# The threshold attention layer of a four-layer graph network: scores in half tiles over three banks, interleaved with exps and weighted sums

**Trace summary.** How to read it: one execution, slowest core, us unless ns; L and a number is a source line. 1 busy time by engine, 2 the same in 40 slices (tenths; PEclk the granted TensorE clock), 3 DMA queues, 4 the chain that set the end, 5 groups by cost and what they waited for, 6 DMA issues and landing times. The chain is left out here.

```text
span 475.6 us, 6395 instructions; the slowest of 8 cores (468.6 to 475.6 us)
## 1 busy us (share of the span) xinstructions
PE 416.8 (88%) x2178; PEld 314.8 (66%) x2178; DVE 368.2 (77%) x591; ACT 335.7 (71%) x522; POOL 240.9 (51%) x191
## 2 busy tenths in 40 slices
PE   6897899989979999999999999999988876893991
PEld 4545568767766787878787878788745665632650
DVE  6776969999658989899998989899747877736113
ACT  4477898899537888889898989889746842862331
POOL 3549899995016064646666665656726004451001
PEclk9667999999859999999999999999999996996997
DMA  5996200000000011011111100111000000000000
GB/s 99 281 197 127 60 2 1 0 1 0 2 0 0 24 22 24 23 24 24 22 22 24 17 11 18 24 24 23 24 1 0 1 0 2 1 0 1 0 0 22
DMA packets 14242, 13.68 MB, mean 29 GB/s; under 512 B 8642, under 2 KB 9858, under 8 KB 14210
## 3 DMA queue, kind: packets, MB, share of 16 engines
q1 hardware_dynamic: 11906, 6.99, 8.1%
q0 software_dynamic: 2304, 6.29, 5.8%
HBM read 15.08 MB, written 0.29 MB: 32 GB/s over the span
## 5 line engine op out<-in xcount | busy, mean ns | idle before, releaser
L1073 DVE TENSOR_TENSOR heads_PTl<-heads_T_ps,heads_PTh 128x512 fp32r<-128x512 f32 x128 | 83.9, 688 | 8.5 <-ACT heads_PTh L966 8.5
L1068 DVE CUSTOM_DVE_ANT_0 heads_neg<-heads_S_ps,program_mask 128x1024 f32<-128x1024 f32 x64 | 77.8, 1219 | 9.3 <-PE heads_S_ps L871 8.5
L975 ACT ACTIVATE heads_P<-heads_neg,heads_nmax 128x1024 f32<-128x1024 f32 x64 | 74.2, 1160 | 12.8 <-DVE heads_nmax L1068 10.3
L966 ACT ACTIVATE heads_PTh<-heads_T_ps 128x512 fp32r<-128x512 f32 x128 | 69.1, 590 | 13.4 <-PE heads_T_ps L883 13.3
L269 POOL TENSOR_TENSOR first_y<-first_y,first_e 128x1024 f32<-128x1024 f32 x31 | 73.4, 2393 | 4.3 <-ACT first_e L527 3.8
L871 PE MATMUL heads_S_ps<-heads_x_cols,heads_y_st 128*128 128x512 f32 x256 | 70.7, 399 | 3.3 <-DVE heads_y_st L1031 2.6
L883 PE MATMUL heads_T_ps<-program_ident,heads_P 128*128 128x128 f32 x512 | 68.4, 274 | 2.0 <-DVE heads_PTl L1073 2.0
L883 PEld LDWEIGHTS heads_T_ps<-program_ident,heads_P 128*128 128x128 f32 x512 | 59.4, 140 | 13.1 <-DVE heads_PTl L1073 5.0
L871 PEld LDWEIGHTS heads_S_ps<-heads_x_cols,heads_y_st 128*128 128x128 f32 x256 | 47.1, 188 | 18.4 <-DVE heads_y_st L1031 5.6
L894 PE MATMUL heads_O_ps<-heads_PTh,heads_x_rows 128*128 128x512 f32 x128 | 56.1, 438 | 0.3 <-DVE heads_att L1042 0.3
L1019 POOL TENSOR_TENSOR heads_cat<-heads_pos,heads_leak 128x512 f32<-128x512 f32 x14 | 18.0, 1289 | 65.6 <-ACT heads_leak L991 65.6
(11 more groups left out here) (367 smaller groups left out, 807.6 us busy)
## 6 DMA issues: line engine op xcount, KB each, us to landing
program_adjT<-in_adjT_dram POOLq DMA_DIRECT2D x8, 512.0 KB, 10.0
heads_rB<-row_dram SPq DMA_DIRECT2D x15, 256.0 KB, 3.9
program_mask<-in_adj_dram POOLq DMA_DIRECT2D x8, 256.0 KB, 19.0
program_wT<-in_WhT_dram SPq DMA_DIRECT2D x2, 256.0 KB
program_w_twice<-in_L_gnn_Wh_dram SPq DMA_DIRECT2D x2, 256.0 KB
program_x<-in_x_dram SPq DMA_DIRECT2D x1, 256.0 KB, 2.9
first_y<-in_HT_dram SPq DMA_DIRECT2D x1, 256.0 KB, 5.8
first_raw_h<-in_H_dram SPq DMA_DIRECT2D x1, 256.0 KB, 6.9
```

The lines of the kernel that those rows point to most:

```text
L966: act.activation(PTh[n % 4][:, :], t_bank(t_item(n // 8, n % 8))[:, :], ACT.Copy).then_inc(pt_hi, 1)
L975: act.activation(P[c % 2][:, i % 4, :], neg[i % 2][:, :], ACT.Exp, bias=nmax[:, i % 2, :], scale=-1.0, accum_out=den[c % 2][:, i % 4:i % 4 ...
L1068: dve.tensor_tensor_reduce(neg[i % 2][:, :], S_ps[r % 2][:, :], k.mask[:, i, :], -1.0, 3.0e38, ALU.add, ALU.min, nmax[:, i % 2, :]).then_i ...
L1073: dve.tensor_tensor(PTl[n % 4][:, :], t_bank(t_item(n // 8, n % 8))[:, :], PTh[n % 4][:, :].bitcast(F32), ALU.subtract).then_inc(pt_lo, 1)
```

**Old kernel.**

- time, median of 3 (lowest to highest): 476.99 us (476.31 to 477.93)
- the profiled execution's own time, and its span: 477.37 us, 475.6 us
- busy: PE, DVE, ACT, POOL: 416.8, 368.2, 335.7, 240.9 us
- the threshold layer: from about 396 to 436.6 us of the span
- granted clock of TensorE, mean of this core: 0.933

**Task.**

```python
def threshold_layer(x, adj, a):          # x: [8, 1024, 64], adj: [1024, 1024]
    s1, s2 = x @ a[:64, 0], x @ a[64:, 0]
    e = s1[:, :, None] + s2[:, None, :]
    e = where(e > 0, e, 0.2 * e)
    att = softmax(where(adj[None] > 0.5, e, NEG_INF), axis=2)
    return elu(einsum('bij,bjc->bic', att, x))

x = layernorm(x + graph_attention_1(x)); x = layernorm(x + heads_and_output(x))
x = layernorm(x + threshold_layer(x, adj, a))
x = layernorm(x + causal(x))
```

**Modification.** Scores are made and uplifted by half tile (unit) instead of by tile; three single banks take turns. The first eight units (half 0 of the targets) come first, and the scores of half 1 are placed between the weighted sums of half 0, their uplifts between its exps. Additions go eight to GpSimd (even units) and eight to VectorE (odd units); VectorE does four of its additions between its masked maxima. The small matmul for the means of lone nodes and the turned results move to the banks of `s2_ps`. The elu takes exp of the value itself and clamps the exp at 1, instead of clamping the value at 0 first.

```diff
--- before.py
+++ after.py
@@ -1305,26 +1305,26 @@
         att = [sb(f"att{i}", [F + 1, 512]) for i in range(2)]
         o = [sb(f"o{i}", [128, 4, F + 1]) for i in range(2)]
         rden = [sb(f"rden{i}", [128, 4]) for i in range(2)]
-        low, elow, joined = (sb(n, [128, 2, 4, F]) for n in ("low", "elow", "joined"))
+        elow, joined = (sb(n, [128, 2, 4, F]) for n in ("elow", "joined"))
         s1_ps, s2_ps, less_ps, sums = pb("s1_ps", [128, N]), pb("s2_ps", [128, N]), pb("less_ps", [128, N]), pb("sums", [128, N])
-        O_ps, sums_ps = sums[0:F + 1, :], s1_ps[:, 384:384 + F + 1]
-        z_ps = (s1_ps, sums)
-        F_ps = [s1_ps[:, 512 * c:512 * c + 4 * (F + 1)].rearrange("p (q f) -> p q f", q=4) for c in range(2)]
+        O_ps, sums_ps = sums[0:F + 1, :], s2_ps[:, 896:896 + F + 1]
+        z_ps = (s1_ps[:, HALVES[0]], s1_ps[:, HALVES[1]], sums[:, HALVES[1]])
+        F_ps = [s2_ps[:, 512 * c:512 * c + 4 * (F + 1)].rearrange("p (q f) -> p q f", q=4) for c in range(2)]
...
         norm = LayerNorm(nc, k, sb, sem, x_done)
         block = ctx.enter_context(nc.Block())
 
-        by_vector = [u for u in range(UNITS) if u >= 4 and u % 2 == 1]
+        by_vector = [u for u in range(UNITS) if u % 2 == 1]
         by_pool = [u for u in range(UNITS) if u not in by_vector]
 
         def add_up(engine, u):
             j, half = u % NT, HALVES[u // NT]
-            engine.wait_ge(up_done, j + 1)
+            engine.wait_ge(up_done, u + 1)
             engine.wait_ge(less_wide, u // NT + 1)
             return engine.tensor_tensor(P[u][:, :], up[:, j, half], (less_ps if u in by_vector else less)[:, half], ALU.add)
 
@@ -1357,15 +1357,15 @@
                 last = pe.transpose(s2_ps[:, tile(t)], s2[:, t:t + 1].broadcast_to([128, 128]), k.ident[:, :])
             last.then_inc(s2_f, 1)
 
-            def scores_of(j):
-
-                wait(pe, up_done, j - 1)
-                for n, ch in enumerate(HALVES):
-                    for t in range(4 * n, 4 * n + 4):
-                        pe.matmul(z_ps[j % 2][:, tile(t)], s1[:, t:t + 1].broadcast_to([128, 128]), k.ident[:, :],
-                                  is_transpose=True, start=(t == 4 * n), stop=False, skip_group_check=True)
-                    last = pe.matmul(z_ps[j % 2][:, ch], ident_half[:, :], k.maskT[:, j, ch], start=False, stop=True, skip_group_check=True)
-                last.then_inc(z_f, 1)
+            def scores_of(u):
+
+                wait(pe, up_done, u - 2)
+                bank, c = z_ps[u % 3], u // NT
+                for q in range(4):
+                    pe.matmul(bank[:, tile(q)], s1[:, 4 * c + q:4 * c + q + 1].broadcast_to([128, 128]), k.ident[:, :],
+                              is_transpose=True, start=(q == 0), stop=False, skip_group_check=True)
+                pe.matmul(bank, ident_half[:, :], k.maskT[:, u % NT, HALVES[c]], start=False, stop=True,
+                          skip_group_check=True).then_inc(z_f, 1)
 
             def spread(c):
                 pe.wait_ge(less_done, c + 1)
@@ -1375,27 +1375,27 @@
 
             pe.wait_ge(s1_done, 1)
             pe.wait_ge(ident_set, 1)
-            for j in range(6):
-                scores_of(j)
+            for u in range(NT):
+                scores_of(u)
             spread(0)
-            for j in range(6, NT):
-                scores_of(j)
-            pe.wait_ge(up_done, NT)
+            scores_of(NT)
+            pe.wait_ge(copied, 1)
             for u in range(UNITS):
-                if u == 1:
-                    spread(1)
-                if u == 2:
+                j, c = u % NT, u // NT
+                if u == NT:
+                    pe.wait_ge(maxed, NT)
                     pe.wait_ge(folded, 3)
                     pe.matmul(sums_ps, ones[:, :], total[:, 6, :], start=True, stop=True).then_inc(sums_f, 1)
-                j, c = u % NT, u // NT
-                pe.wait_ge(copied, 1)
                 pe.wait_ge(e_done, u + 1)
-                if u == NT:
+                pe.matmul(O_ps[:, HALVES[c]], values[:, j, :], P[u][:, :], start=(j == 0), stop=(j == NT - 1)).then_inc(av_done, 1)
+                if u < NT - 1:
+                    scores_of(NT + 1 + u)
+                if u == 3:
+                    spread(1)
+                if u in (NT + 4, UNITS - 1):
+
+                    c = 0 if u < UNITS - 1 else 1
                     pe.wait_ge(means_done, 1)
-                pe.matmul(O_ps[:, HALVES[c]], values[:, j, :], P[u][:, :], start=(j == 0), stop=(j == NT - 1)).then_inc(av_done, 1)
-                if u in (NT + 4, UNITS - 1):
-
-                    c = 0 if u < UNITS - 1 else 1
                     pe.wait_ge(att_done, c + 1)
                     for q in range(4):
                         last = pe.transpose(F_ps[c][:, q, :], att[c][:, tile(q)], k.ident[0:F + 1, 0:F + 1])
@@ -1403,9 +1403,9 @@
 
         @block.scalar
         def _(act):
-            def uplift(j):
-                act.wait_ge(z_f, j + 1)
-                act.activation(up[:, j, :], z_ps[j % 2][:, :], ACT.Prelu, bias=s2[:, j:j + 1], alpha=SLOPE).then_inc(up_done, 1)
+            def uplift(u):
+                act.wait_ge(z_f, u + 1)
+                act.activation(up[:, u % NT, HALVES[u // NT]], z_ps[u % 3], ACT.Prelu, bias=s2[:, u % NT:u % NT + 1], alpha=SLOPE).then_inc(up_done, 1)
 
             def widen(c):
                 act.wait_ge(less_f, c + 1)
@@ -1416,16 +1416,14 @@
                 act.activation(att[c][:, :], O_ps[:, HALVES[c]], ACT.Copy).then_inc(att_done, 1)
 
             def elu(c):
-                act.wait_ge(low_done, c + 1)
-                act.activation(elow[:, c, :, :], low[:, c, :, :], ACT.Exp).then_inc(elow_done, 1)
-
-            for j in range(6):
-                uplift(j)
+                act.wait_ge(o_done, c + 1)
+                act.activation(elow[:, c, :, :], o[c][:, :, 0:F], ACT.Exp).then_inc(elow_done, 1)
+
+            for u in range(NT):
+                uplift(u)
             widen(0)
-            for j in range(6, NT):
-                uplift(j)
             for u in range(UNITS):
-                if u == 4:
+                if u == NT - 1:
                     widen(1)
                 if u == NT + 4:
                     take(0)
@@ -1434,6 +1432,8 @@
                 else:
                     act.wait_ge(t_pool, by_pool.index(u) + 1)
                 act.activation(P[u][:, :], P[u][:, :], ACT.Exp).then_inc(e_done, 1)
+                if u < NT:
+                    uplift(NT + u)
             elu(0)
             take(1)
             norm.squares(act, 0)
@@ -1473,16 +1473,15 @@
                 dve.wait_ge(r_done, c + 1)
                 dve.tensor_tensor(o[c][:, :, 0:F], o[c][:, :, 0:F], rden[c][:, :].unsqueeze(2).broadcast_to([128, 4, F]),
                                   ALU.mult).then_inc(o_done, 1)
+
+            def finish(c):
+
                 dve.wait_ge(o_done, c + 1)
-                dve.tensor_scalar(low[:, c, :, :], o[c][:, :, 0:F], 0.0, None, ALU.min).then_inc(low_done, 1)
-
-            def finish(c):
-
-                dve.wait_ge(elow_done, c + 1)
-                dve.scalar_tensor_tensor(out=joined[:, c, :, :], in0=o[c][:, :, 0:F], scalar=0.0, in1=elow[:, c, :, :], op0=ALU.max,
+                dve.scalar_tensor_tensor(out=joined[:, c, :, :], in0=o[c][:, :, 0:F], scalar=0.0, in1=norm.x[c], op0=ALU.max,
                                          op1=ALU.add).then_inc(join_done, 1)
                 dve.wait_ge(join_done, c + 1)
-                dve.scalar_tensor_tensor(out=norm.x[c], in0=joined[:, c, :, :], scalar=-1.0, in1=norm.x[c], op0=ALU.add,
+                dve.wait_ge(elow_done, c + 1)
+                dve.scalar_tensor_tensor(out=norm.x[c], in0=elow[:, c, :, :], scalar=1.0, in1=joined[:, c, :, :], op0=ALU.min,
                                          op1=ALU.add).then_inc(x_done, 1)
 
             scores(k.a2_b, 0, s2, s2_product, s2_done)
@@ -1492,12 +1491,15 @@
             for t in range(4):
                 maximum(t)
             below(0)
-            for t in range(4, NT):
-                maximum(t)
-            below(1)
+            for u, tiles in ((1, (4,)), (3, (5, 6)), (5, (7,)), (7, ())):
+                add_up(dve, u).then_inc(t_vector, 1)
+                for t in tiles:
+                    maximum(t)
+                if 7 in tiles:
+                    below(1)
             dve.tensor_scalar(lone[:, :], nmax[:, :], -0.5 * MASKED, None, ALU.is_ge).then_inc(lone_done, 1)
-            for u in by_vector:
-                if u == by_vector[2]:
+            for u in range(NT + 1, UNITS, 2):
+                if u == NT + 3:
                     dve.wait_ge(lone_done, 1)
                     dve.wait_ge(sums_f, 1)
                     dve.tensor_tensor(means[:, :, :], sums_ps.unsqueeze(1).broadcast_to([128, NT, F + 1]),
```

(38 more changed lines are left out.)

**Effect.** Change in run time: +0.34%.

The changed kernel takes 477.95 us (median of 20) against 476.55 us (20 of the kernel before): ratio 1.0034, interval 1.0021 to 1.0046. By the medians it is slower by 1.4 us, by the ratio by 0.34%. The bound of 0.3%, which parts the forecast's cases, lies inside the interval: that the kernel is slower is shown, on which side of the bound it stands is not.

What follows compares the result with a forecast made beforehand. TensorE was taken to set the pace from 400 to 436 us of the span. The terms 0.2 (hole) + 0.4 (stall) - 0.7 (tail) gave -0.1 us, so 477.0 us was predicted, between 475.7 and 478.5.

Steps and rivals of the forecast that it cites:

- the forecast's cases: Whole kernel: faster by over 0.3% (chance 0.13), within 0.3% (0.71), slower by over 0.3% (0.16).
- the likeliest case: Whole kernel: time within 0.3% of the kernel before, no change that can be measured, chance 0.71.
- the sum for the layer: Layer: 0.2 us for the moved hole, 0.4 for the second widening's stall, minus 0.7 in the tail, giving -0.1 us.
- the hole moves and stays: TensorE before the first weighted sum: hole of 1.82 us becomes about 2.3, first weighted sum near 409.3, net +0.2 us.
- a hole costs only its length: TensorE around the hole: the +0.2 us counts idle time and seven moved half tiles (4.6 us), no clock term.
- The stall at the second widening: Mixed part: widening stands between two exps, TensorE has about 0.1 us in hand per unit, so it stalls 0.4 us.
- The steady mixed part: Mixed part elsewhere: ScalarE's uplift and exp, about 1.1 us, should hide under TensorE's 1.53 us a unit.
- the case named against the forecast: Mixed part: uplift and exp round trip 0.25 us too long, seven units add 1.8 us, about 478.8 us; no chance of its own.
- The elu: VectorE tail: without the clamp saves 0.29 us and most of a 0.48 us exp wait; 0.7 us taken off in all.

**Why the prediction was right, and what its sum missed.**

The forecast was 477.0 us, between 475.7 and 478.5, with no measurable change as the likeliest case. The kernel took 477.95 us, which lies in the range, and is slower by 0.34% (0.21 to 0.46), where the likeliest case ended at 0.3%. The range held in part by luck: the sum for the layer was -0.1 us and the traces show +1.24, two terms of the sum being absent and a third too small, with unlike signs. The forecast also started from 476.99 us, a median of three; over 20 executions the kernel before took 476.55.

**Main cause.** The reordering took no idle time from TensorE. It put 7 of 16 half tiles of scores (a half tile, or unit, is 128 sources against 512 targets; units 8 to 15 belong to the second half of the targets) behind the hole (TensorE's idle time before the first weighted sum), which stayed, and left TensorE one half tile ahead of its weighted sums. In the means of eight cores: +0.43 us from the hole's place and length, +0.85 from the granted clock that fell behind it, +1.0 from two stalls, -1.03 from the elu; together +1.25, against +1.24 measured. With two more half tiles of scores in the hole, and the rest two places earlier, the kernel took 0.9939 of the time of the kernel before.

**That the hole moves and stays** was forecast, and it did. The chain from the first bound on the maxima over the spread, the widening, GpSimd's first addition and the first exp has to run before any weighted sum. The first weighted sum was put 13.3 us behind the layer's first matmul and came at 12.9 on the slowest core; the hole was put at 2.3 us and is 2.2. Its net cost, forecast as 0.2, is 0.43 in the means: the kernel before was priced from one core, and over all eight its first weighted sum comes 0.5 us earlier (17.19 against 17.69 us). The term differs between cores, from +0.2 where the clock came back late at the layer's beginning to +0.7 where it came back early (four cores of each in both kernels), and the kernel before with the new elu alone, which is the same up to there, gave 17.31 instead of 17.19, so it is known to about 0.1 us.

**That a hole costs only its length** was the step that failed. The sum had nothing for the clock. On four of eight cores the granted clock fell behind it to its lower level, and two weighted sums with two half tiles took 4.73 us instead of 3.04. With four matmuls of ones in the hole no core had the fall, the stretch from the first weighted sum to the matmul for the means was 12.4 us on all eight where the four cores had taken 14.1, and the ratio went from 1.0034 to 1.0001 (0.9981 to 1.0020). With the hole of the kernel before lengthened from 1.82 to 2.48 us all eight cores had it, and the weighted sums took 1.58 us longer (one execution). The trace of before could have suggested the question. At the layer's beginning TensorE had stood without a matmul for 5.83 us, and on core 3 the first scores, 4 us later, still ran at a granted clock of 0.50; a half tile's four transposes took 1.06 us there and 0.60 in the next (timeline, then the windows view of the first):

```profile
399.99 1.06 PE L1365 MATMUL threshold_s_ps<-program_ident,threshold_s 128*128 128x128 f32 x4
...
401.26 0.60 PE L1365 MATMUL threshold_s_ps<-program_ident,threshold_s 128*128 128x128 f32 x4
```

```profile
399.99:401.26 1.27, 1.27 (x6) 1.02 (x6) 0.92 (x1) 0.00 (x0) 0.00 (x0) 0.50 0.00 0
```

**The stall at the second widening**, forecast at 0.4 us because the widening stands between two exps where TensorE has about 0.1 us in hand, came as forecast: 0.27 us of waiting in the trace, and the weighted sum of unit 7 starts 0.43 us late. It is not tied to that place. With the widening moved to the exp of unit 4 the stall appeared at unit 5, equally long. What makes it is the margin: from the moment when TensorE goes on behind a half tile, that half tile's uplift and the exp behind it take 1.46 us to let the next weighted sum start, and TensorE with one half tile ahead has 1.52 us of work, so whatever else ScalarE does in between shows almost in full.

**The stall at unit 8** was missed. There are no more scores to fill TensorE's time behind unit 7, so its work drops from 1.52 us to a weighted sum and a small matmul, 1.04. In the changed kernel the exp of unit 8 comes late because of GpSimd's late addition; with the widening early it comes late because of the uplift before it. The two stalls together cost 1.0 us: with three half tiles ahead from the second weighted sum on, and the hole unaltered, first to last weighted sum took 19.34 us on the cores with the clock up, against 20.4.

**The steady mixed part**, where uplift and exp should hide under TensorE's work, came as forecast, and so the case named against the forecast (a round trip 0.25 us too long, 478.8 us, above the range's own end) did not come: undisturbed units took 1.51 us against 1.53 forecast, though each uplift and exp returned with less than 0.1 us to spare. Uplift and exp (`Prelu` and `Exp`) alternate 0.52 to 0.58 us from start to start, so alternating them costs nothing visible. The Trainium skill, page "ScalarE: Activation LUTs", section "Rules for kernel authors", gives about 2.7 us for every switch to a different set of tables; no such gap stands between the two here.

**The elu** was undersized: 0.7 us forecast, 1.03 measured, and 1.04 with the elu alone in the kernel before. The 0.7 is what the first half gains: VectorE's stretch from the division to the norm's sum shrinks there from 2.16 to 1.44 us, and the second half's begins 0.68 us sooner behind the last weighted sum. The second half then gains 0.36 us of its own (2.16 to 1.80), most of it the clamp of 0.29 that is gone, and that part the sum left out.

**What to carry to other kernels.**

In this kernel the interleaving of two phases paid only through the work that it put into the hole: ask what chain opens the second phase, and place as much of the first phase behind its start as the chain lasts; here three half tiles instead of one made the difference between 1.0034 and 0.9939. Separate such a change from what comes with it: beside the kernel with the new elu alone (layer 40.04 us) the interleaving as built cost 2.15 us, and with three half tiles ahead it gained 1.03. Count how much work the pacing engine has in hand against the round trip, at the end of the interleaved part above all, where the filling runs out. And look at the granted clock behind every hole on all cores, not on the slowest alone.

**What the runs showed of the hardware.**

The fall of the clock behind a hole differs between cores that run the same program. Over the profiled executions, one of each kernel:

| hole | kernels | cores with the fall |
|---|---|---|
| 0.89 to 1.25 us | three half tiles of scores ahead | 0 of 8 |
| 1.27 to 1.42 us (behind 1.27 us of ones) | hole filled with ones | 0 of 8 |
| 1.81 to 1.82 us | before, elu alone | 0 of 16 |
| 2.19 to 2.34 us | changed kernel, widening early, scores of three units behind the hole | 13 of 24 |
| 2.48 us | before with a longer hole | 8 of 8 |

Among the 24 cores with nearly the same hole, those where TensorE came to its first scores early (3.57 to 3.91 us behind the layer's first matmul, as the clock had come back sooner) all had the fall, 12 cores; of the 12 at 3.97 or 3.98 us only one had it. So the length of such a hole does not decide alone, the fall on one core says little about the next, and the cores that gained up to 0.4 us at the beginning of the layer paid 1.7 us later. The Trainium skill, page "TensorE: Matmul & The Clock Gate", Part 1, section "What's actually happening", says of what the clock gate looks at that it "doesn't reset when your kernel starts"; that the same hole met a fall on 13 of 24 cores is in line with it. Why just the early cores have it the runs do not show.
